# Two of 12.5 token tiles of a sparse feed-forward layer computed from gathered weight rows

### What is the reference?

```python
x = x + xattn(layernorm(x), ctx_4096, Wq, Wk, Wv, Wo)
xf = layernorm(x).reshape(1600, 1024)                 # the kernel calls the x before this norm x1
inter = xf @ c1_w.T @ c2_w.T                          # (1600, 3584), rank 16
blk = inter.reshape(1600, 56, 64)
idx = argmax(blk, axis=-1) + arange(0, 3584, 64)      # (1600, 56): one row of each block
h = relu(einsum('bkm,bm->bk', w1[idx], xf))           # w1: (3584, 1024)
x = x + einsum('bk,bkm->bm', h, w2t[idx])             # w2t: (3584, 1024)
```

### Which lines change?

The first 256 tokens (two tiles of 128) of the sparse layer leave the dense path, which goes on with 1344 tokens: 4 groups of 336 columns in `hidden_layer`, and 10.5 instead of 12.5 token tiles in the last stage, now a function of its own, `project_down`, without hardware loops. The gate and the choice of rows stay as they were for all tokens. For the two tiles, the row numbers are made from the choice, GpSimd gathers 128 rows of 4 KB at a time with an indirect DMA, and VectorE computes one dot product a token and gathered row (112 of 128 x 1024), clips, and adds rows times values up (112 more). 78 of the dots stand in `hidden_layer`, three in each block after the first pair; the other 34 dots and the 112 sums are spread over the units of `project_down`. VectorE's loop over pairs is unrolled. The stores of the last stage move from GpSimd's queue to SyncE's; buffers are shared to make room, and semaphores of the early stages are cleared and used again. The diff, cut to its core:

```diff
-        raw = [sb(f"raw{i}", [P, hidden]) for i in range(R)]
+        ring = [sb(f"raw{i}", [P, hidden]) for i in range(R)]
+        raw = [keep[t] if t < len(keep) else ring[t % R] for t in range(NT)]
...
-                sp.dma_start(raw[t % R][:n, :], source[a:a + n, :]).then_inc(landed[t % R], 16)
+                sp.dma_start(raw[t][:n, :], source[a:a + n, :]).then_inc(landed[t % R], 16)
...
+class SparseTiles:
+    R_HIDDEN, R_DOWN, PER_PAIR = 4, 8, 6
+    def __init__(self, sem, S, groups, per, idx, keep, value, w1, w2t, residual):
+        self.S, self.groups, self.tokens = S, groups, S * P
+        self.idx, self.keep, self.value, self.w1, self.w2t, self.residual = idx, keep, value, w1, w2t, residual
+        self.gathered = [sem(f"row_gathered{i}") for i in range(max(self.R_HIDDEN, self.R_DOWN))]
+        self.done, self.clipped = sem("row_done"), sem("value_clipped")
+        dots = [("in", n % S, n // S) for n in range(S * groups)]
+        sums = [("out", n % S, n // S) for n in range(S * groups)]
+        count = self.PER_PAIR * (groups // per - 1)
+        self.hidden, late = dots[:count], dots[count:]
+        self.down = []
+        for n, step in enumerate(sums):
+            self.down += late[len(late) * n // len(sums):len(late) * (n + 1) // len(sums)]
+            self.down.append(step)
+        self.pairs = groups // per - 1
+        where = {step: k for k, step in enumerate(self.down)}
+        assert all(("in", s, g) not in where or where["in", s, g] < where["out", s, g] for _, s, g in sums)
+    def gather(self, pool, kind, s, g, row):
+        return pool.indirect_dma_start(row[:, :], None, (self.w1 if kind == "in" else self.w2t)[:, :],
+                                       bass.IndirectOffsetOnAxis(self.idx[:, s, g:g + 1], 0))
+    def column(self, s, g):
+        return self.value[:, g * self.S + s:g * self.S + s + 1]
+    def dot(self, dve, s, g, row):
+        return dve.tensor_tensor_reduce(row[:, :], row[:, :], self.keep[s][:, :], 1.0, 0.0, ALU.mult, ALU.add,
+                                        self.column(s, g))
+    def clip(self, dve, steps):
+        at = self.value[:, steps[0]:steps[-1] + 1]
+        return dve.tensor_scalar(at, at, 0.0, None, ALU.max)
+    def axpy(self, dve, s, g, row, total):
+        return dve.scalar_tensor_tensor(out=total[:, :], in0=row[:, :], scalar=self.column(s, g), in1=total[:, :],
+                                        op0=ALU.mult, op1=ALU.add)
+def hidden_layer(nc, sem, w1, x1t, c2s, zs, h_dram, ident, ident_bf, sparsity, stored, sparse, spare):
...
-    tokens = x1t.shape[3]
+    skip = sparse.tokens
+    tokens = x1t.shape[3] - skip
...
-    parts = ((0, 8), (8, tt - 8))
+    parts = ((sparse.S, 8), (sparse.S + 8, tt - 8 - sparse.S))
...
-        raw = [sb(f"raw{i}", [P, hidden]) for i in range(2)]
+        raw = [spare[0], sb("raw1", [P, hidden])]
...
-        h = [sb(f"h{i}", [P, tokens]) for i in range(2)]
+        h = [spare[1][:, i * tokens:(i + 1) * tokens] for i in range(2)]
+        base = keys[:, :sparse.groups]
+        ring = [sb(f"ring{i}", [P, hidden]) for i in range(slots)]
...
+            pool.wait_ge(made, 2)
+            pool.iota(base, [[sparsity, sparse.groups]], base=sparsity, channel_multiplier=0,
+                      allow_small_or_imprecise_dtypes=True).then_inc(base_made, 1)
...
+            for k, (kind, s, g) in enumerate(sparse.hidden):
+                pool.wait_ge(idx_made, g // per + 1)
+                if k >= slots:
+                    pool.wait_ge(dotted, k - slots + 1)
+                sparse.gather(pool, kind, s, g, ring[k % slots]).then_inc(gathered[k % slots], 16)
...
+            def indices(i):
+                at = slice(i * per, (i + 1) * per)
+                dve.tensor_tensor(sparse.idx[:, :, at],
+                                  base[:, at].rearrange("q (a c) -> q a c", a=1).to_broadcast([P, sparse.S, per]),
+                                  lead[:, :sparse.S * per].rearrange("q (a c) -> q a c", a=sparse.S),
+                                  ALU.subtract).then_inc(idx_made, 1)
+            def dot(k):
+                kind, s, g = sparse.hidden[k]
+                dve.wait_ge(gathered[k % slots], 16 * (k // slots + 1))
+                sparse.dot(dve, s, g, ring[k % slots]).then_inc(dotted, 1)
...
+                    dots = [] if first else [sparse.PER_PAIR * (i - 1) + sparse.PER_PAIR // 2 * p + n
+                                             for n in range(sparse.PER_PAIR // 2)]
                     if early:
                         for k in range(NP):
                             pick(0, 0, k)
+                            if k == 0:
+                                indices(0)
                     if late:
                         pick(1, 1 - m, 1)
                     if more or p == 0:
                         low_part(j + 1, 1 - p, 0)
                     if more and not early:
                         pick(i + 1, 1 - m, 2 * p)
+                        if p == 0:
+                            indices(i + 1)
                     if more or p == 0:
                         low_part(j + 1, 1 - p, 1)
                     evacuate(i, p, 0)
+                    for k in dots[:1]:
+                        dot(k)
                     evacuate(i, p, 1)
                     if more:
                         pick(i + 1, 1 - m, 0 if early else 2 * p + 1)
+                        if early:
+                            indices(i + 1)
+                    for k in dots[1:2]:
+                        dot(k)
                     evacuate(i, p, 2)
+                    for k in dots[2:]:
+                        dot(k)
                     evacuate(i, p, 3)
+                if not first:
+                    dve.wait_ge(dotted, sparse.PER_PAIR * i)
+                    sparse.clip(dve, range(sparse.PER_PAIR * (i - 1), sparse.PER_PAIR * i)).then_inc(clipped, 1)
             dve.wait_ge(made, 2)
+            dve.wait_ge(base_made, 1)
             low_part(0, 0, 0)
             low_part(0, 0, 1)
-            over_pairs(dve, body)
+            for i in range(pairs):
+                body(i, i % 2, i + 1 < pairs, i == 0)
...
+def project_down(nc, sem, left, left_stored, weights, residual, out, sparse):
...
+    units = []
+    for h in range(halves):
+        units += [(h, t, m) for m in range(quads) for t in range(2)]
+        units += [(h, t, m) for t in range(2, tiles) for m in range(quads)]
...
+    steps = sparse.down
+    past = len(sparse.hidden)
+    rows_in = [len(range(i, past, sparse.R_HIDDEN)) if i < sparse.R_HIDDEN else 0 for i in range(sparse.R_DOWN)]
+    slots = sparse.R_DOWN
+    gathered, consumed, clipped = sparse.gathered, sparse.done, sparse.clipped
+    x_landed, x_stored = sem("w2_x_landed"), sem("w2_x_stored")
+    share = len(steps) / (NU - 6)
+    take = [(int(share * u), int(share * (u + 1))) if u < NU - 6 else (len(steps), len(steps)) for u in range(NU)]
+    take[NU - 7] = (take[NU - 7][0], len(steps))
...
+        ring = [sb(f"ring{i}", [P, halves * cols]) for i in range(slots)]
+        ys = [sb(f"ys{s}", [P, halves * cols]) for s in range(sparse.S)]
...
+            def store(n):
+                h, t = order[n]
+                sp.wait_ge(added, n + 1)
+                sp.dma_start(out[t * P + sparse.tokens:t * P + sparse.tokens + heights[t], h * cols:(h + 1) * cols],
+                             y[n % 2][:heights[t], :]).then_inc(stored[n % 2], 16)
...
+            for u, (h, t, m) in enumerate(units):
+                n = h * tiles + t
+                if t == 0:
+                    load_w(h * quads + m)
+                if u == 0:
+                    for before, count in left_stored:
+                        sp.wait_ge(before, count)
+                load_left(u)
+                if u == 1:
+                    for s in range(sparse.S):
+                        sp.dma_start(ys[s][:, :], sparse.residual[s * P:(s + 1) * P, :]).then_inc(x_landed, 16)
+                if m == 2:
+                    load_residual(n)
+                if m == 4 and (t >= 2 or (t == 0 and h)):
+                    if t == 2:
+                        store(n - 2)
+                    store(n - 1)
+            store(len(order) - 1)
+            for s in range(sparse.S):
+                sp.wait_ge(consumed, past + len(steps))
+                sp.dma_start(out[s * P:(s + 1) * P, :], ys[s][:, :]).then_inc(x_stored, 16)
+            for p in range(2):
+                sp.wait_ge(stored[p], 16 * (len(order) // 2))
+            sp.wait_ge(x_stored, 16 * sparse.S)
...
+        @block.gpsimd
+        def _(pool):
+            for k, (kind, s, g) in enumerate(steps):
+                if k >= slots:
+                    pool.wait_ge(consumed, past + k - slots + 1)
+                sparse.gather(pool, kind, s, g, ring[k % slots]).then_inc(gathered[k % slots], 16)
...
+            def sparse_step(k):
+                kind, s, g = steps[k]
+                row = ring[k % slots]
```

(221 more changed lines are left out.)

### What does the profiler show before the change?

One profiled execution on the slowest core, in us unless ns is written; L12 is line 12 of the kernel. 1 busy time (PEld: TensorE's weight loads), 2 busy tenths in 40 slices (PEclk: granted clock), 3 DMA queues, 4 the chain that ended last, 5 costly groups with the idle time before them and its releaser, 6 DMA issues. The chain is left out here.

```text
span 3776.5 us, 53987 instructions
## 1 busy us (share of the span) xinstructions
PE 3592.4 (95%) x18762; PEld 3188.5 (84%) x18762; DVE 2086.1 (55%) x3570; ACT 1439.3 (38%) x2676; POOL 608.7 (16%) x901
## 2 busy tenths in 40 slices
PE   6999999899998999999998999997899999899999
PEld 5888887899998888888886886885899999788787
DVE  5555575777665777777775334333666666322422
ACT  4333343444334777777764223224111111222321
POOL 0000000000003666677661000000000000000000
PEclk8999999999999999999998999998999999999999
DMA  3333333454443333333335445443111111444543
GB/s 123 98 104 98 103 96 101 111 133 115 120 122 109 106 106 106 106 105 89 105 82 171 130 119 181 124 122 119 46 60 69 71 65 63 155 128 122 183 125 96
DMA packets 506580, 414.08 MB, mean 110 GB/s; under 512 B 174596, under 2 KB 424452, under 8 KB 506388
## 3 DMA queue, kind: packets, MB, share of 16 engines
q1 hardware_dynamic: 500964, 395.52, 36.1%
q0 software_dynamic: 4368, 14.00, 1.1%
q10 hardware_dynamic: 1056, 2.10, 0.2%
HBM read 292.85 MB, written 118.69 MB: 109 GB/s over the span
## 5 line engine op out<-in xcount | busy, mean ns | idle before, releaser
L1992 PE MATMUL wo_acc<-wo_w,wo_l 128*128 128x512 f32 (+1 forms) x2496 | 574.5, 392 | 24.3 <-DVE wo_l L1942 24.0
L426 PE MATMUL kv_bank<-kv_wo,kv_so 128*128 128x512 f32 x2436 | 574.8, 395 | 15.5 <-DVE kv_wo L518 11.2
L1992 PEld LDWEIGHTS wo_acc<-wo_w,wo_l 128*128 128x128 f32 (+1 forms) x2496 | 461.4, 185 | 137.2 <-DVE wo_w L1966 26.7
L426 PEld LDWEIGHTS kv_bank<-kv_wo,kv_so 128*128 128x128 f32 x2436 | 457.9, 190 | 110.3 <-issue 16.7
L814 PE MATMUL pr_bank<-pr_xo,pr_wp 128*128 128x400 f32 x2688 | 498.7, 347 | 29.0 <-ACT pr_s L881 13.4
L1992 PE MATMUL w_acc<-w_w,w_l 128*128 128x512 f32 (+1 forms) x2184 | 502.1, 392 | 21.2 <-DVE w_l L1942 21.2
L814 PEld LDWEIGHTS pr_bank<-pr_xo,pr_wp 128*128 128x128 f32 x2688 | 493.5, 190 | 31.8 <-DVE pr_wp L898 24.0
L26 PE MATMUL hid_acc<-x1t,hid_w 128*128 128x400 f32 x2688 | 509.6, 347 | 1.8 <-DVE hid_h L1755 1.3
L1992 PEld LDWEIGHTS w_acc<-w_w,w_l 128*128 128x128 f32 (+1 forms) x2184 | 403.5, 185 | 119.6 <-DVE w_w L1966 23.1
L26 PEld LDWEIGHTS hid_acc<-x1t,hid_w 128*128 128x128 f32 x2688 | 488.1, 189 | 2.6 <-issue 1.6
L1310 PE MATMUL outs<-pt,v 128*128 128x384 f32 (+3 forms) x1536 | 347.2, 348 | 27.7 <-DVE pt L1408 13.9
(11 more groups left out here) (171 smaller groups left out, 3804.2 us busy)
## 6 DMA issues: line engine op xcount, KB each, us to landing
wo_l_raw<-o_scratch SPq DMA_DIRECT2D x192, 256.0 KB, 2.8
w_l_raw<-h_scratch SPq DMA_DIRECT2D x168, 256.0 KB, 2.9
pair_raw<-in_L_xattn_Wq_dram SPq DMA_DIRECT2D x64, 512.0 KB, 5.9
q_scratch<-pr_out SPq DMA_DIRECT2D x128, 200.0 KB, 2.5
o_scratch<-o_stage SPq DMA_DIRECT2D x64, 400.0 KB, 3.7
q_raw<-q_scratch SPq DMA_DIRECT2D x64, 384.0 KB, 3.2
stage<-in_ctx_dram SPq DMA_DIRECT2D x45, 512.0 KB, 4.4
h_scratch<-hid_h SPq DMA_DIRECT2D x28, 800.0 KB, 3.7
```

Source lines behind the costliest of these rows:

```text
L426: last = pe.matmul(bank[:, BANK[i], :], so[:, i, a, c, :], wo[:, i, e, c, :], start=(not opened and c == 0 and (a, e) == PAIRS[0]), stop=( ...
L1992: last = pe.matmul(acc[p][:rows, :], l[j % 2][:, a, k, :rows], w[:, c, m * per + k, :], start=(m == 0 and k == 0 and (a, c) == PAIRS[0]), ...
```

### How long did it take before?

| what | before |
|---|---|
| time, median of 3 runs (lowest to highest) | 3780.05 us (3776.37 to 3783.52) |
| the profiled execution's own time | 3778.14 us |
| its span in the profile | 3776.5 us |
| TensorE busy with matmuls | 3592.4 us (95%) |
| VectorE busy | 2086.1 us (55%) |
| ScalarE busy | 1439.3 us (38%) |
| GpSimd busy | 608.7 us (16%) |
| DMA moved | 414.08 MB, mean 110 GB/s |
| the software DMA queue (GpSimd's) | 14.00 MB, 1.1% of 16 engines' span |

### What happened to the run time?

Run time went down by 1.5%.

The kernel takes 3720.24 us (median of three, 3718.66 to 3725.45) against 3780.05 us: a ratio of 0.9845, 95% interval 0.9823 to 0.9868. It is 59.8 us faster, inside the predicted range and 35 us above the predicted time. The profiled execution, the slowest of the three, took 3725.45 us (3778.14 us before); its span is 3723.7 us. So the two profiles account for 52.7 of the 59.8 us. Busy: TensorE 3479.5 us (93%), VectorE 2323.2 us (62%), ScalarE 1415.3 us (38%), GpSimd 837.3 us (22%). DMA moved 520.73 MB, a mean of 140 GB/s; the software queue 124.90 MB at 10.1% of 16 engines' span.

The account below looks back on a forecast made before the run. TensorE was taken as the limit where the change acts, moving to VectorE in the hidden layer; 3780 minus 46 minus 52, with a few microseconds for new waits, gave 3685 us, within 3640 to 3765.

Parts of the forecast that it names:

- Hidden layer: In the hidden layer, VectorE's loop of some 18.9 us a block would exceed TensorE's 17.8, saving about 46 us.
- Last stage, the bytes: In the last stage, 146 gathers would take half of the DMA engines on top of 0.46, nearly full.
- Last stage, what nearly full engines cost: In the last stage, weight loads at the start of each half would wait: 25 us charged against 77 saved.
- The way to slower: In the last stage, gathers at 4 us each would take 584 us instead of 450; kernel near 3815 us.

### Why was the prediction right on the direction and 35 us off?

**What made the kernel faster.** The kernel went from 3780.05 to 3720.24 us, because 256 of 1600 tokens left TensorE's dense products, and TensorE had set the pace in both stages. The hidden layer fell from 572.6 to 534.8 us (37.8 us, where 46 were predicted) and the last stage from 529.8 to 518.8 us (11.0 us, where 52 were predicted). Much of the gain was held back by two waits, and each went with a move that left all work in place: four buffers instead of two for the loads of the left operand (the hidden values, 256 KB a load) in the last stage brought the kernel from 3720.2 to 3674.4 us, and the dots placed ahead of the wait for the mask brought it to 3691.8 us. The two moves were not tried together.

**Hidden layer: the limit right, the size partly by luck.** The prediction read off two matmul widths that 336 columns would take 150 ns; they took 152. It said that VectorE's loop, with three dots between the mask's arrival and the next weights' low part, would set the block at 18.9 us against TensorE's 17.8, and that 46 us would come. A block took 19.1 us on average (534.8 over 28) and 37.8 us came. But the blocks were not alike. TensorE waited 14 times, 30.8 us in all, for that low part, in one block of two: away from the layer's two ends such a block took 19.8 us, with 17.4 us of work on VectorE, where the prediction had spread VectorE's work evenly over the blocks. The block between two of these took 17.2 us, or 18.6 us where the granted clock was 0.91 instead of 1.00. So the loop was longer than predicted in one block and no limit in the next, and that the average comes so near to 18.9 us is partly luck. With the dots moved ahead of the wait for the mask a block took 17.8 us (498.4 over 28), with the same work on VectorE and TensorE never idle between 2900 and 3150 us: the loop's order was the cause.

**Last stage, the bytes: right.** The prediction put the DMA engines at about 0.96 of their share with the gathers. It was 0.90 at the pace that the stage had, and 0.96 once four buffers let TensorE run.

**Last stage, what nearly full engines cost: the step that failed.** The prediction took 77 us for the matmuls that go and charged 25 us for waits, mainly at the weight loads at the start of each half. 66 us were lost (77 minus 11.0), and 52 of them came back when the left operand's loads got four buffers (518.8 to 466.4 us): these were lost along the whole stage, at those loads. About 13 us stayed, 6 of them ahead of the stage's first matmul; the other 7 were not followed up. The loads have two buffers. A buffer's round is the landing, ScalarE's high part (0.6 us) and VectorE's low part (0.7 us), after which the next load may go. With the landing at 2.9 us before, that is 4.2 us; TensorE needs 5.5 us for two units of 12 matmuls at 228 ns, so the loads were hidden. Beside the gathers the landing took 4.6 us, and the round 5.9 us without any hand-over: longer than TensorE's two units, so the loads set the pace: 24 matmuls took 6.4 us at the measured 265 ns, and ScalarE's waits for these loads rose from 8.1 to 269.7 us. The 4.2 and the 5.5 us stood in the trace before, and left 1.3 us for a later landing; the prediction asked how full the engines would be and not how long a load would then take against the time that two buffers cover.

Three runs bear this out. With 138 of the 146 gathers of this stage left out the landing was 2.8 us and the kernel took 3670.9 us. With every gather and byte kept and four buffers, the landing was 5.2 us and the kernel took 3674.4 us: four buffers cover 11 us of TensorE's time. With VectorE's dots and sums of this stage cut to 8 of 1024 columns nothing came (3731.2 us), although the waits that TensorE shows name VectorE: it only passed on what it was waiting for. Part of the 52 us shows inside TensorE's busy time: a matmul's share of it rose from 228 to 243 ns between 3300 and 3650 us, at a mean granted clock of 0.97 instead of 1.00. Whether the lower clock accounts for all of it was not separated; both were gone with four buffers (228 ns, 1.00).

The gathers came from GpSimd's queue and the left operand's loads from SyncE's, and this did not keep them apart: the loads landed after 4.6 us beside the gathers, and after 2.8 us with nearly all of them left out. The Trainium skill says so in "DMA: Bandwidth & Descriptors", section "Issuing engines are not separate DMA queues": DMAs run on the same 16 engines and interleave, whichever engine started them. The traces agree, as far as these two landing times go.

**The way to slower did not come about.** The prediction saw 3815 us if a gather took GpSimd and the DMA engines 4 us. GpSimd was occupied 1.05 us by one, and the DMA engines 1.5 us (GpSimd's queue took 43.1% of the 16 engines over 518 us, for 146 gathers). A gather landed after 5.8 us, but eight buffers hid that: VectorE shows no wait for a gathered row in the stage.

### What carries over to other kernels?

When new traffic is put beside a stream of loads, don't stop at the sum of bytes: compare the landing time under load, plus the stages that free the buffer, with the time that its buffers cover (their number times the consumer's time for one). Two buffers that were ample at 2.9 us cost 52 us at 4.6 us, and two more of 2 KB a partition won them back. When work is added to an engine off the critical path, put it where that engine already waits, and when a wait names that engine, look at what the engine itself was waiting for.

### What had not been expected of the hardware

The DMA engines ran at a share of 0.96 and 313 GB/s, with 512-byte pieces and 4 KB rows mixed, without delaying the computation: TensorE was busy 98% of the time from 3300 to 3650 us. Only the landing of 256 KB went from 2.9 to 5.2 us. An indirect DMA of 128 rows of 4 KB occupied GpSimd for 1.05 us, about twice the 0.54 us of the direct store of a tile in the kernel before.
